# A four-layer graph network on one core: ScalarE's registers in one load, layer 3's sums a group later, layer 2's one-hot columns loaded

## Chip, cores and metric

One core of a Trainium2 chip runs the whole program in one launch. The metric is the device time of an execution in microseconds. The time before is the median of three executions.

## The reference, cut to what matters

There are 6250 nodes with 256 features each and 100000 edges sorted by their target node `dst`. Four layers follow each other, and each adds its result to `x`:

```python
h = relu(layernorm(x)); x = x + L0(h)   # attention over heads of a node, gathers of 6250 rows
h = relu(layernorm(x)); x = x + L1(h)   # sum over edges of (h @ W)[src] * norm, into dst
h = relu(layernorm(x)); x = x + L2(h)   # 8 heads: q[dst] . (k[src] + ep), softmax over the edges
                                        # of a target, sum of attn * v[src]; then a feed-forward
h = relu(layernorm(x)); x = x + L3(h)   # 8 heads: leaky(a_src[src] + a_dst[dst] + a_edge),
                                        # softmax over the edges of a target, sum of attn * xp[src]
```

The softmax of layers 2 and 3 needs a maximum and a denominator over all edges of one target.

## The kernel before

**Steps.** The sorted edges are walked in NS = 832 steps. A step is one block of 128 edges against one tile j of 128 target nodes; a block that crosses a tile's border takes two steps. `walk_tables` makes the tables of the walk: for each step its first edge, its tile, the bank of PSUM that sums the tile (tile number mod 4, times 512 columns), and the place in `acc` where the tile before it is put. They lie in `k.steps` as four rows of one value for each step (OWN, CLEAR, LAST, SLOT).

**One step of a sum.** GpSimd gathers the 128 source rows with an indirect DMA (L669 in layer 1, L1068 in layers 2 and 3). VectorE makes a one-hot matrix `sel` of edges against nodes by comparing `iota` with `drel` (L706, L1221), four steps at a time. TensorE multiplies it with the gathered or weighted rows into the step's bank (L750, L1281). ScalarE copies the previous tile's bank to `acc` (L799, L1369) and clears the bank after next (L784, L1334). A step waits for the clear of a bank and for the sum two steps back, so the four banks go round.

**Registers.** The banks and places differ from step to step, so ScalarE and TensorE read them from `k.steps` into registers with `offsets` (L631), four steps of one row at a time. ScalarE needs three rows (LAST, SLOT, CLEAR) and so makes three loads of four values every four steps.

**Layer 1** (`layer1_edges`) also writes what the later layers use again: the transposed one-hot matrices in bf16 (`one_hot_rows`, L686: `selb` is turned on TensorE, copied to `turned` on VectorE and stored by SyncE's queue), and the edge parts.

**Layers 2 and 3** (`attention_edges`, called as "e2" with `scored` true and as "e3") work on groups of G = 16 steps; there are 52 groups. Each engine runs its own stream, written out by hand in ticks: `ticks` unrolls 32 ticks into one turn of a loop, and at tick u an engine does what is due for the step u minus a lag. The lags are: load of the transposed one-hot at 0, its use on TensorE (L1302 or L1307) at 5 and 6, layer 2's scores on VectorE (L1237, L1250, L1255) at 7 to 10, the chain of the maximum at ticks 6 to 15 of the next group (`maxima`: eight small steps on VectorE with transposes on TensorE between them and one exp on ScalarE, `e_drop`), the exp of the logits at tick 0 after it (L1358), the weights `wgt` and `sel` on VectorE at 34 (L1221, L1224), and the sums on TensorE at 32 + LATE = 38. Before a group's first sum VectorE multiplies the open bank by a factor `fac` (L1213, "scaled" below) which corrects for a maximum that rose; it stands at tick 6 in VectorE's stream, waits for all sums of earlier groups, and TensorE's sums of the group wait for it. The gathered rows lie in a ring of U = 32 steps which `wgt` frees; `sel` and `wgt` lie in rings of 16. Each engine does its stream strictly in order, so a wait holds up everything behind it.

In layer 3, TensorE also runs two matmuls on zeros ahead of each sum (FILL = 2, `idle`, L1279), and looks up `a_dst` with three matmuls for each step (L1307), one for each of three bf16 parts. In layer 2, the rings lie in the room of `xr` (the rows of x, 6272 KB), which is stored to `rows_kept` ahead and loaded back behind the stage. In layer 3 they have a tile of their own (`le_room`) and `xr` stays.

## Time and profile before

| | us |
|---|---|
| median of 3 executions (5541.88 to 5553.52) | 5547.8 |
| the profiled execution | 5557.91 |
| its span | 5556.1 |
| TensorE busy | 3654.7 (66%) |
| VectorE busy | 3300.9 (59%) |
| GpSimd busy | 2913.2 (52%) |
| ScalarE busy | 2283.5 (41%) |
| mean granted TensorE clock | 0.860 |

No engine is busy throughout: the program is a row of stages, and three of them are edge walks. By the times of their first and last gathers and sums, layer 1's lies at 578 to 1662 us, layer 2's at 1909 to 3530 and layer 3's at 4145 to 5409. In the rows below, PE is TensorE's matmuls, PEld its weight loads, DVE VectorE, ACT ScalarE, POOL GpSimd and SP SyncE; a "q" behind a name is the engine's queue of register and DMA-issuing instructions. "issue" is waiting that the profile puts down to no other engine. A group's mean is of the time of one instruction.

### The profile page before, as it was taken

How to read it: one execution, taken by the hardware profiler on the slowest of the kernel's cores; microseconds unless marked ns; L12 is line 12 of the kernel's file. 1: busy time of each engine (PE TensorE's matmuls, PEld its weight loads, DVE VectorE, ACT ScalarE, POOL GpSimd, SP SyncE). 2: the span in 40 equal slices, each digit the busy share in tenths (PEclk: the TensorE clock that was granted, in tenths of full speed). 3: DMA queues.
4: the chain of work that ended last, by engine and by line, in shares of the span. 5: the costliest groups of instructions: out<-in, count | busy, mean ns of one | idle time of the engine just before them, and what ended most of it. 6: DMA issues, size and time to landing. Idle time of an engine off the chain costs nothing. (4 is left out here: it accounts for less than half of the span.)

```text
span 5556.1 us, 101114 instructions
## 1 busy us (share of the span) xinstructions
PE 3654.7 (66%) x18328; PEld 2616.0 (47%) x18329; DVE 3300.9 (59%) x7103; ACT 2283.5 (41%) x6607; POOL 2913.2 (52%) x2871
## 2 busy tenths in 40 slices
PE   1033677777773877666666667489977777777770
PEld 0022455554552744444444444279964555555540
DVE  6434455555556588888888788362225555555559
ACT  2123445545542134444444444433334444444443
POOL 2143677777760265555555555140017666666646
PEclk9976899999886878888888898699988988888895
DMA  4321556566552465565555556200024444444431
GB/s 128 86 70 59 146 167 170 166 168 169 166 162 77 128 178 163 171 168 163 169 168 168 160 167 169 84 1 0 0 78 127 119 118 117 117 119 120 118 80 46
DMA packets 488061, 687.82 MB, mean 124 GB/s; under 512 B 196723, under 2 KB 361937, under 8 KB 487597
## 3 DMA queue, kind: packets, MB, share of 16 engines
q0 software_dynamic: 154832, 464.50, 30.5%
q1 hardware_dynamic: 333020, 221.40, 13.4%
q14 instruction: 183, 1.49, 0.1%
q8 instruction: 26, 0.43, 0.0%
HBM read 591.76 MB, written 95.43 MB: 124 GB/s over the span
## 5 line engine op out<-in xcount | busy, mean ns | idle before, releaser
L1068 POOL DMA_INDIRECT e_got<-t_kv,srct x832 | 905.6, 1088 | 674.5 <-DVE xr L1224 480.4
L1068 POOL DMA_INDIRECT e_got<-t_xp,srct x832 | 857.2, 1030 | 368.0 <-issue 239.3
L1369 ACT ACTIVATE acc<-e_sum x1664 | 646.5, 389 | 981.6 <-PE e_sum L1281 681.4
L669 POOL DMA_INDIRECT l_got<-t,srct x832 | 823.7, 990 | 253.6 <-PE l_sum L750 133.8
L750 PE MATMUL l_sum<-l_got,l_sel 128*128 128x256 f32 x1664 | 627.7, 467 | 290.6 <-DMA l_got<-t,srct 258.6
L1281 PE MATMUL e_sum<-xr 128*128 128x264 f32 x1664 | 597.4, 467 | 151.1 <-ACT e_sum L1334 110.6
L1334 ACT ACTIVATE e_sum<-e_zeros 128x264 f32 (+1 forms) x1672 | 653.6, 391 | 24.6 <-POOL e_zeros L1064 21.8
L1281 PE MATMUL e_sum<-le_room 128*128 128x264 f32 x1664 | 589.3, 440 | 0.0
L1302 PE MATMUL e_pq<-acc,xr 128*128 x1664 | 534.7, 453 | 72.9 <-DVE xr L1250 62.4
L799 ACT ACTIVATE acc<-l_sum x832 | 318.1, 382 | 539.1 <-PE l_sum L750 508.7
L1279 PE MATMUL e_sum<-e_idle 128*128 128x248 bf16 x1664 | 353.6, 299 | 244.4 <-ACT e_sum L1334 121.4
L750 PEld LDWEIGHTS l_sum<-l_got,l_sel 128*128 128x128 f32 x1664 | 284.0, 213 | 452.0 <-issue 447.9
L1281 PEld LDWEIGHTS e_sum<-xr 128*128 128x128 f32 x1664 | 319.1, 216 | 297.3 <-issue 255.1
L1302 PEld LDWEIGHTS e_pq<-acc,xr 128*128 128x128 f32 x1664 | 361.8, 229 | 204.5 <-issue 141.9
L719 DVE CAST l_turned<-l_pr 128x512 bf16<-128x512 f32 x208 | 143.8, 691 | 333.3 <-PE l_pr L768 308.5
L1063 POOL MEMSET e_idle<- 128x512 bf16 x2 | 1.0, 524 | 637.3 <-POOLq L1758 430.5
L784 ACT ACTIVATE l_sum<-l_zeros 128x256 f32 (+1 forms) x836 | 320.0, 383 | 11.5 <-POOL l_zeros L665 11.4
L1250 DVE TENSOR_TENSOR xr<-xr,e_pq 128x512 f32<-128x512 f32 x416 | 278.7, 676 | 66.8 <-PE e_pq L1302 56.6
L1237 DVE TENSOR_TENSOR xr<-e_got,xr 128x1024 f32<-128x1024 f32 x208 | 253.5, 1219 | 105.0 <-DMA e_got<-t_kv,srct 104.9
L1281 PEld LDWEIGHTS e_sum<-le_room 128*128 128x128 f32 x1664 | 292.7, 220 | 17.3 <-issue 0.3
L1279 PEld LDWEIGHTS e_sum<-e_idle 128*128 128x128 bf16 x1664 | 120.9, 103 | 365.1 <-issue 314.5
L596 PE MATMUL p_pj_t<-ident,p_pj_z 128*128 128x128 f32 x392 | 82.5, 296 | 305.4 <-ACT p_pj_z L569 303.6
(288 smaller groups left out, 6726.2 us busy)
## 6 DMA issues: line engine op xcount, KB each, us to landing
e_selt<-one_hot_rows SPq DMA_DIRECT2D x416, 128.0 KB, 2.9
l_ef<-in_edge_attr_dram SPq DMA_DIRECT2D x832, 32.0 KB
one_hot_rows<-l_turned SPq DMA_DIRECT2D x208, 128.0 KB
l_got<-t,srct POOLq DMA_INDIRECT x832
layer_edge_part<-l_ep SPq DMA_DIRECT2D x52, 256.0 KB
xr<-layer_edge_part SPq DMA_DIRECT2D x52, 256.0 KB, 3.8
e_got<-t_kv,srct POOLq DMA_INDIRECT x832
e_got<-t_xp,srct POOLq DMA_INDIRECT x832
```

Source lines behind the costliest of these rows:

```text
L669: pool.indirect_dma_start(got[:, t % R, :], None, table, bass.IndirectOffsetOnAxis(k.src[:, t:t + 1], 0)).then_inc(s_got[t % R], 16)
L750: nc.tensor.matmul(banks[:, ds(at[0][u % 4], D)], sel[:, u % 8, :], got[:, u % R, :], start=False, stop=True, skip_group_check=True).then_ ...
L784: clear = lambda at: nc.scalar.activation(banks[:, at], zeros[:, :], ACT.Copy).then_inc(s_clear, 1)
L799: nc.scalar.activation(k.acc[:, ds(at[1][u % 4], D)], banks[:, ds(at[0][u % 4], D)], ACT.Copy).then_inc(s_acc, 1)
L1068: pool.indirect_dma_start(got[:, t % U, :], None, table, bass.IndirectOffsetOnAxis(k.src[:, t:t + 1], 0)).then_inc(s_got[t % U // 4], 16)
L1237: nc.vector.tensor_tensor(prod[:, slot % 8:slot % 8 + 4, :].rearrange("p s (h c) -> p s h c", h=H), got[:, slot:slot + 4, 0:D].rearrange(" ...
L1250: nc.vector.tensor_tensor(two, two, pq[:, m * 512:m * 512 + 2 * D], ALU.mult).then_inc(s_mul, 1)
L1279: nc.tensor.matmul(banks[:, ds(own_bank[0][a % 4] + AW, 512 - AW)], idle[:, 0:P], idle[:, 0:512 - AW], start=False, stop=True, skip_group_ ...
L1281: nc.tensor.matmul(banks[:, ds(own_bank[0][a % 4], AW)], sel[:, a % 16, :], wgt[:, a % 16, :], start=False, stop=True, skip_group_check=Tr ...
L1302: last = nc.tensor.matmul(pq[:, 2 * n * D // 2:2 * n * D // 2 + D], one_hot, k.acc[:, ds(tile + AW, D)], start=True, stop=True)
L1334: clear = lambda at: nc.scalar.activation(banks[:, at], zeros[:, :], ACT.Copy).then_inc(s_clear, 1)
L1369: nc.scalar.activation(k.acc[:, ds(at[1][r % 4], AW)], banks[:, ds(at[0][r % 4], AW)], ACT.Copy).then_inc(s_acc, 1)
```

## The change

- `k.steps` becomes 3 x 832 wide. Its first row holds, for each step, the three values that ScalarE needs side by side, and the new `evictions` loads the twelve of four steps in one call. A row PART holds the tile times 24 for layer 3's lookup.
- Layer 1 stores `selb` too, the one-hot columns in bf16, to `one_hot_columns` (one more DMA of 128 KB for four steps on SyncE's queue), and VectorE waits for the store of the same buffer before it writes `selb` again.
- Layer 2 no longer makes `sel` on VectorE. SyncE loads it in bf16 from `one_hot_columns` at lag 24, and ScalarE copies it to float32 at lag 33. TensorE's sums wait for that copy too. LATE goes from 6 to 8.
- Layer 3: LATE goes from 6 to 24, the rings of `sel` and `wgt` from 16 to 32 steps, and "scaled" moves with it to tick 8, a group later; `fac` gets two buffers. The two idle matmuls are gone. One matmul of 24 columns takes the place of the three lookups, and VectorE adds the three parts with a reduction (one more instruction a group). The larger rings lie in `xr`, which is stored ahead of the projection and loaded back behind the stage.
- In layer 2 some small tiles move into the room of `xr`.

```diff
-OWN, CLEAR, LAST, SLOT = 0, 32, 64, 96
+EVICT, OWN, SLOT, PART = 0, 32, 64, 96
+IN_ACT, IN_PE = 4, 4
...
+def evictions(nc, k, s):
+
+    v = offsets(nc, k.steps[EVICT:EVICT + 1, ds(s * 3, 3 * IN_ACT)], mybir.EngineType.Activation, (NT - 1) * AW)
+    return [a if n % 3 == 1 else nc.s_assert_within(
+        a, 0, (BANKS - 1) * 512, skip_runtime_bounds_check_because="a bank's number, two bits") for n, a in enumerate(v)]
...  layer1_edges
                         sp.dma_start(k.selt_dram.ap()[:, ds(f * (4 * P), 4 * P)], turned[:, n, :]).then_inc(s_put[n], 16)
+                        sp.dma_start(k.selb_dram.ap()[:, ds(f * (4 * P), 4 * P)],
+                                     selb[:, n, :, :].rearrange("p s c -> p (s c)")).then_inc(s_put[n], 16)
...
                         wait(dve, s_row, f - 1)
+                        wait(dve, s_put[u // 4 % 2], (it * (U // 8) + u // 8) * 32)
...
-                    if u % 4 == 0:
-                        for n, row in enumerate((LAST, SLOT, CLEAR)):
-                            at[n] = offsets(nc, k.steps[row:row + 1, ds(s, 4)], mybir.EngineType.Activation,
-                                            (NT - 1) * AW if row == SLOT else (BANKS - 1) * 512)
+                    if u % IN_ACT == 0:
+                        at[0] = evictions(nc, k, s)
+                    last, slot, clean = at[0][3 * (u % IN_ACT):3 * (u % IN_ACT) + 3]
...  attention_edges
-    U, LAG, LATE = 2 * G, 40, 6
+    U = 2 * G
+    LATE, RING = (8, 16) if scored else (24, 32)
+    LAG = -(-(U + LATE + 1) // 4) * 4
...
+                    if scored and (q := quad(it, u, U - 8)):
+                        f, slot, t = q
+                        n = slot // 4 % 4
+                        wait(sp, s_sel, f - 3)
+                        sp.dma_start(selb[:, n, :], k.selb_dram.ap()[:, ds(f * (4 * P), 4 * P)]).then_inc(s_selb[n], 16)
...
-                            nc.vector.tensor_tensor(per_step(lg[:, par, :]), last_cols(par),
-                                                    per_step(pq[:, par * 512:par * 512 + FW]), ALU.add).then_inc(s_stat, 1)
+                            nc.vector.tensor_reduce(
+                                per_step(lg[:, par, :]),
+                                pq[:, par * 512:par * 512 + 3 * FW].rearrange("p (s m h) -> p s h m", m=3, h=H), AX.X,
+                                ALU.add).then_inc(s_stat, 1)
+                            own(b, "parts")
+                            nc.vector.tensor_tensor(per_step(lg[:, par, :]), per_step(lg[:, par, :]), last_cols(par),
+                                                    ALU.add).then_inc(s_stat, 1)
...
-                    if g := group(it, u, LATE, 2):
+                    if g := group(it, u, LATE % G, 2 + LATE // G):
...
-                        wait(dve, s_mm, t - 12)
+                        wait(dve, s_mm, t + 4 - RING)
+                        if not scored:
+                            nc.vector.tensor_tensor(
+                                sel[:, slot % RING:slot % RING + 4, :], k.iota[:, :].unsqueeze(1).to_broadcast([P, 4, P]),
+                                k.drel[:, ds(t, 4)].unsqueeze(2).to_broadcast([P, 4, P]), ALU.is_equal)
...  TensorE
+                        if a % 4 == 0 and scored:
+                            pe.wait_ge(s_sel, it * QB + a // 4 + 1)
...
-                        for n in range(FILL if not scored else 0):
-                            nc.tensor.matmul(banks[:, ds(own_bank[0][a % 4] + AW, 512 - AW)], idle[:, 0:P],
-                                             idle[:, 0:512 - AW], start=False, stop=True, skip_group_check=True)
...
-                                    for part_ in range(3):
-                                        last = nc.tensor.matmul(pq[:, o:o + H], one_hot,
-                                                                a_dst[:, ds(tile * H + part_ * (NT * H), H)],
-                                                                start=(part_ == 0), stop=(part_ == 2))
+                                    o = slot // G * 512 + (slot % G + n) * 3 * H
+                                    last = nc.tensor.matmul(pq[:, o:o + 3 * H], one_hot, a_dst[:, ds(tile, 3 * H)],
+                                                            start=True, stop=True)
...  ScalarE
+                    if scored and (q := quad(it, u, U + 1)):
+
+                        f, slot, t = q
+                        n = slot // 4 % 4
+                        act.wait_ge(s_selb[n], 16 * (it * 2 + (u - U - 1) // G + 1))
+                        wait(act, s_mm, t + 4 - RING)
+                        nc.scalar.activation(sel[:, slot % RING:slot % RING + 4, :].rearrange("p s c -> p (s c)"),
+                                             selb[:, n, :], ACT.Copy).then_inc(s_sel, 1)
...  gnn_kernel, layer 3
+                        sp.dma_start(k.x_dram.ap(), xrv).then_inc(s_keep3, 16)
                 row_stats(nc, "p16", k, None)
                 project(nc, "p17", k, xrv, ACT.Relu, [(w3t, None, AW, None, [(0, AW, t_xp)], None),
...
-            with nc.sbuf_tensor("le_room", [P, ROOM], F32) as room:
-                attention_edges(nc, "e3", k, t_xp, 0, a_parts, room[:, :])
+            attention_edges(nc, "e3", k, t_xp, 0, a_parts, xrv)
...
-            load(nc, "ld5", [(b3[:, :], spread(bias3)), (g3[:, :], spread(gamma3)), (be3[:, :], spread(beta3))])
+            load(nc, "ld5", [(xrv, k.x_dram.ap()), (b3[:, :], spread(bias3)), (g3[:, :], spread(gamma3)), (be3[:, :], spread(beta3))])
```

## Rows read from the trace of the kernel before

**Rows 1.** Windows by stage: length, busy us of PE, PEld, DVE, ACT, POOL (instructions), clock, DMA share, GB/s

```profile
578.00:1662.00 1084.00, 803.13 (x3744) 560.02 (x3744) 558.99 (x1248) 541.70 (x1669) 823.97 (x833) 0.90 0.60 167
1909.00:3487.00 1578.00, 1082.28 (x3654) 718.57 (x3654) 1308.21 (x2248) 661.44 (x1901) 903.79 (x831) 0.85 0.60 169
4145.00:5369.00 1224.00, 910.72 (x6072) 620.33 (x6072) 639.92 (x1574) 545.90 (x1695) 856.29 (x831) 0.87 0.44 120
5369.00:5409.00 40.00, 30.54 (x168) 19.24 (x168) 18.48 (x39) 24.45 (x78) 0.95 (x1) 0.94 0.05 9
```

**Rows 2.** Costliest groups: layer 1's gathers (busy us, mean ns, idle before)

```profile
L669 POOL DMA_INDIRECT l_got<-t,srct x832 | 823.7, 990 | 253.6 <-PE l_sum L750 133.8
```

**Rows 3.** Waits in layer 2, 2000 to 3400 us: total, times, longest

```profile
POOL e_got L1068 <- DVE xr L1224: 444.7, 180, 5.8
ACT e_ex L1358 <- issue: 91.4, 22, 4.9
DVE xr L1237 <- DMA e_got<-t_kv,srct: 77.5, 64, 2.3
DVE xr L1221 <- ACT e_ex L1358: 53.8, 22, 3.1
```

**Rows 4.** Groups by line of layer 2: VectorE's sel, ScalarE's bf16 copy

```profile
L1221 DVE TENSOR_TENSOR xr<-iota,drel 128x512 f32<-128x512 f32 x208 | 141.2, 679 | 56.0 <-ACT e_ex L1358 56.0
L1348 ACT ACTIVATE xr<-e_selt 128x512 f32<-128x512 bf16 x208 | 129.6, 623 | 29.3 <-PE e_pq L1302 26.3 <-DMA e_selt<-one_hot_rows 2.9
```

**Rows 5.** Timeline of layer 2: start, duration of sel and wgt on VectorE

```profile
2602.39 0.68 DVE L1221 TENSOR_TENSOR xr<-iota,drel 128x512 f32<-128x512 f32 x1
2602.99 1.25 DVE L1224 TENSOR_TENSOR xr<-e_got,e_ex 128x1056 f32<-128x1056 f32 x1
```

**Rows 6.** DMA queue of instructions, 2000 to 3400 us: packets, MB, share

```profile
q14 instruction: 120, 0.98, 0.2%
```

**Rows 7.** The same queue in layer 3, 4240 to 5360 us

```profile
q14 instruction: 8, 0.07, 0.0%
```

**Rows 8.** Register loads at L631: ns min/median/max, first and last start

```profile
L631 ACTq TENSOR_LOAD <-steps x522: 309/479/494, 701.9 to 1597.9; - x174
L631 ACTq FUSED_REGOPS  x500: 46/52/52, 701.9 to 1597.8; - x167
L631 PEldq TENSOR_LOAD <-steps x174: 329/332/346, 702.4 to 1596.5; - x174
L631 DVEq TENSOR_LOAD <-steps x104: 302/308/549, 1959.1 to 5389.5; - x104
```

**Rows 9.** Waits in layer 3, 4240 to 5360 us: total, times, longest

```profile
DVE e_sum L1213 <- PE e_sum L1281: 171.9, 21, 8.3
POOL e_got L1068 <- DVE le_room L1224: 128.8, 46, 5.0
DVE e_sum L1213 <- ACT e_sum L1334: 125.2, 26, 7.8
```

**Rows 10.** Groups by line of layer 3: gathers, fill matmuls, sums

```profile
L1068 POOL DMA_INDIRECT e_got<-t_xp,srct x832 | 857.2, 1030 | 368.0 <-issue 239.3 <-DVE le_room L1224 128.8
L1279 PE MATMUL e_sum<-e_idle 128*128 128x248 bf16 x1664 | 353.6, 299 | 244.4 <-ACT e_sum L1334 121.4 <-issue 80.8 <-DVE e_sum L1213 38.3
L1281 PE MATMUL e_sum<-le_room 128*128 128x264 f32 x1664 | 589.3, 440 | 0.0
```

**Rows 11.** Timeline of layer 3 around one "scaled": start, duration

```profile
4610.84 1.09 PE L1281 MATMUL e_sum<-le_room 128*128 128x264 f32 x2
4613.36 0.44 DVE L1213 TENSOR_TENSOR e_sum<-e_sum,e_fac 128x264 f32 x1 [8.26 <-PE e_sum L1281]
4614.16 0.61 PE L1281 MATMUL e_sum<-le_room 128*128 128x264 f32 x2
```

**Rows 12.** DMA issues around layer 2: KB each, us from issue to landing

```profile
xr<-rows_kept SPq DMA_DIRECT2D x1, 6272.0 KB, 17.8
...
t_kv<-p_pj_b SPq DMA_DIRECT2D x46, 132.0 KB, 1.7
```

More of the change, by code:

```diff
@@ L42 @@
 RW = P + 3
-ROOM = 16 * (P + AW)
-FILL = 2
 KT = D // P
@@ L364, in _ @@
                 dve.wait_ge(s_ijback, 48)
-                bank = lambda row: nc.vector.tensor_scalar(row, row, BANKS - 1, 9, ALU.bitwise_and, ALU.logical_shift_left)
-                own, clear, last, slot = (k.steps[n:n + 1, :] for n in (OWN, CLEAR, LAST, SLOT))
-                v(nc.vector.tensor_scalar(own, all_j[OWN:OWN + 1, :], 0.0, None, ALU.add))
-                v(nc.vector.tensor_scalar(clear, all_j[CLEAR:CLEAR + 1, :], 2.0, None, ALU.add))
-                v(nc.vector.tensor_scalar(last, all_j[LAST:LAST + 1, :], 3.0, None, ALU.add))
-                v(nc.vector.tensor_scalar(slot, all_j[SLOT:SLOT + 1, :], float(AW), None, ALU.mult))
-                for row in (own, clear, last):
-                    v(bank(row))
+                evict = k.steps[EVICT:EVICT + 1, :].rearrange("p (s r) -> p r s", r=3)
+                own, slot, part = (k.steps[n:n + 1, 0:NS] for n in (OWN, SLOT, PART))
+                j_of = lambda n: all_j[n:n + 1, :]
+                v(nc.vector.tensor_scalar(evict[:, 0, :], j_of(EVICT), 3.0, None, ALU.add))
+                v(nc.vector.tensor_scalar(evict[:, 1, :], j_of(EVICT), float(AW), None, ALU.mult))
+                v(nc.vector.tensor_scalar(evict[:, 2, :], j_of(EVICT), 2.0, None, ALU.add))
+                v(nc.vector.tensor_scalar(slot, j_of(SLOT), float(AW), None, ALU.mult))
+                v(nc.vector.tensor_scalar(part, j_of(PART), float(3 * H), None, ALU.mult))
+                v(nc.vector.tensor_scalar(own, j_of(OWN), 0.0, None, ALU.add))
+                for row in (own, evict[:, 0, :], evict[:, 2, :]):
+                    v(nc.vector.tensor_scalar(row, row, BANKS - 1, 9, ALU.bitwise_and, ALU.logical_shift_left))
                 for c0 in range(0, NT + NC, NC):
@@ L445, in globals_of @@
     k.src = sb("srct", [P, NS], I32)
-    k.steps = sb("steps", [P, NS], I32)
+    k.steps = sb("steps", [P, 3 * NS], I32)
     walk = sb("walk", [P, NS], I32)
@@ L749, in body @@
                         pe.wait_ge(s_got[u % R], 16 * fills(it, u, U, R) + k.seen[u % R])
-                        nc.tensor.matmul(banks[:, ds(at[0][u % 4], D)], sel[:, u % 8, :], got[:, u % R, :], start=False,
+                        nc.tensor.matmul(banks[:, ds(at[0][u % IN_PE], D)], sel[:, u % 8, :], got[:, u % R, :], start=False,
                                          stop=True, skip_group_check=True).then_inc(s_mm, 1)
@@ L975, in attention_edges @@
         got = sb("got", [P, U, first + AW])
-        sel = part_of_room(16, P)
-        wgt = part_of_room(16, AW)
+        sel = part_of_room(RING, P)
+        wgt = part_of_room(RING, AW)
         if scored:
             prod, ep, tr = part_of_room(8, D), part_of_room(2, G * C), part_of_room(2, 4 * P)
-        else:
-            ae = sb("ae", [P, 2, FW])
+            part, run, mx, zeros = part_of_room(2 * P), part_of_room(P), part_of_room(P), part_of_room(AW)
+            lg, ex = part_of_room(2, FW), part_of_room(2, FW)
+            sel0 = part_of_room(P)[0:H, :]
+            selb = sb("selb", [P, 4, 4 * P], BF16)
+        else:
+            ae, sel0 = sb("ae", [P, 2, FW]), sb("sel0", [H, P])
+            part, run, mx, zeros = sb("part", [P, 2 * P]), sb("run", [P, P]), sb("mx", [P, P]), sb("zeros", [P, AW])
+            lg, ex = sb("lg", [P, 2, FW]), sb("ex", [P, 2, FW])
         selt = sb("selt", [P, 4, 4 * P], BF16)
-        idle = sb("idle", [P, 512], BF16)
         flags = sb("flags", [P, 2, RW])
-        lg = sb("lg", [P, 2, FW])
-        ex = sb("ex", [P, 2, FW])
-        part = sb("part", [P, 2 * P])
-        run = sb("run", [P, P])
-        mx = sb("mx", [P, P])
         cols = sb("cols", [P, 4, G])
@@ L1005, in attention_edges @@
         s_selt = [sem(f"sselt{n}") for n in range(4)]
+        s_selb, s_sel = [sem(f"sselb{n}") for n in range(4)] if scored else None, sem("ssel")
         s_key, s_mul, s_dot = sem("skey"), sem("smul"), sem("sdot")
@@ L1753, in _, with split3 @@
                     sp.wait_ge(s_out[n], 16 * len(range(n, NT, U)))
-def split3(nc, a, parts, n):
+def split3(nc, a, parts):
     with nc.semaphore("split3") as s_v, nc.Block() as block:
@@ L1761, in _ @@
             v = Chain(dve, s_v)
+            a3 = a.rearrange("p (t h) -> p t h", h=H)
             for m in range(3):
-                part = parts[:, m * n:(m + 1) * n]
-                v(nc.vector.tensor_copy(part, a))
-                v(nc.vector.tensor_tensor(a, a, part, ALU.subtract))
+                part = parts.rearrange("p (t m h) -> p t m h", m=3, h=H)[:, :, m, :]
+                v(nc.vector.tensor_copy(part, a3))
+                v(nc.vector.tensor_tensor(a3, a3, part, ALU.subtract))
 def denominators(nc, tag, k, rd):
@@ L1939, in _ @@
                         dve.wait_ge(s_w, KT)
+                with nc.Block() as block:
+                    @block.sync
+                    def _(sp):
+                        sp.dma_start(k.x_dram.ap(), xrv).then_inc(s_keep3, 16)
                 row_stats(nc, "p16", k, None)
```

79 lines of the change are left out of this document (38 added, 41 removed).

## The prediction, made before the changed kernel ran

> **What bounds the kernel now.** I read the windows by stage first, then the waits and the groups by line of each edge walk, and at last the timeline over one group of 16 steps. The windows [rows 1] show three walks of 832 steps with different limits.
>
> Layer 1 takes 1084 us, 1.30 us a step. GpSimd's gathers are busy 990 ns each and idle 253.6 / 832 = 0.305 us before each [rows 2], together 1.295 us a step or 1077 us. So the stage is GpSimd's pace, and 0.305 us is the gap of a queue that never really waits.
>
> Layer 2 takes 1578 us from first to last gather, 30.3 us for each of its 52 groups. GpSimd waits 444.7 us in a 1400 us stretch for VectorE's `wgt`, which frees the ring [rows 3]. VectorE is busy 1308 of 1578 us [rows 1], and nearly all the rest of its time is three waits: for gathers (77.5), for TensorE, and for ScalarE's exp (53.8) [rows 3]. VectorE is the bound. The wait for the exp is a matter by itself: ScalarE stands still 91.4 us in 22 pieces ahead of it, put down to "issue" [rows 3]. 1400 us hold 22 or 23 turns of the loop of two groups, so this is once a turn, at the loop's top, 4.2 us each. In the same stretch the DMA queue of instructions moved 120 packets; in layer 3, where no such piece is seen, it moved 8 [rows 6, 7].
>
> Layer 3 takes 1224 us, 23.5 us a group, and then 40 us for the last sums [rows 1]. Gathers at 1030 ns with the gap of 0.305 make 1.335 us a step, 21.4 us a group, 1111 us in all [rows 10]. The missing 113 us is GpSimd waiting for `wgt` (128.8 us with the gaps in it) [rows 9]. Who holds VectorE? "Scaled", at L1213: 171.9 + 125.2 = 297 us in 1120 us, 6.2 us a group, waiting for TensorE's sums or ScalarE's clears [rows 9]. In the timeline VectorE stands 8.26 us there while TensorE does six sums at 1.09 us the pair of matmuls, its slower clock level; at the faster it is 0.61 [rows 11].
>
> **Part 1, ScalarE's registers.** Now: three loads of 479 ns with 52 ns of address work each, 1.59 us for four steps [rows 8]. Does a load cost by instruction or by register? VectorE's load of one value takes 308 ns, TensorE's of four 332 [rows 8]: by instruction. I take one load of 531 ns with its address work, so 1.06 us less for four steps. Bounds: nothing saved (cost by register), or 1.1. None of it is on the path in layer 1, where GpSimd sets the pace and ScalarE is busy 542 of 1084 us [rows 1]; so 0 there. In layers 2 and 3 it is cover for what follows.
>
> The Trainium skill's page "Runtime: NRT & Kernel Launch" (Instruction fetch mechanics) puts such a load at about 200 ns a register even in bulk, though from HBM. By that estimate twelve registers would cost 2.4 us against the 1.59 us measured for the same twelve today, ScalarE would reach about 5 us of queue time in layer 1's four steps, and the sum would be up to 20 us higher. The rows speak against it.
>
> **Part 2, layer 2's one-hot columns.** VectorE loses 208 instructions of 679 ns [rows 4]; from start to start they cost 0.60 us, since the next starts under the end [rows 5]: 208 x 0.60 = -125 us (bounds -110 to -141). ScalarE gains 208 copies of the form of L1348, 623 ns [rows 4], 130 us; the loads that go give back 208 x 1.06 = 220 us. It is busy 661 of 1578 us [rows 1] and does the copy seven ticks before the sum that needs it, so I count the copy at 0. If that cover is gone (ScalarE stands behind the wait for `e_drop`), TensorE's sums come late, and since "scaled" waits for them, so does VectorE: at worst 0.62 us a quad, +130.
>
> The loop's top: ScalarE's turn loses 18 register loads and 18 address instructions (nine times three become nine) and gains eight copies with two waits each. It gets somewhat shorter and lies elsewhere, so the refetch of instructions may go. VectorE waits 53.8 us in 1400, 60 in the stage, for it [rows 3]; I take -45 (bounds 0 and -95, with the late gathers that follow each of them).
>
> What is late next? VectorE would come to 30.3 - 2.4 - 0.9 = 27.0 us a group. TensorE is busy 1082 / 52 = 20.8 us of it and GpSimd needs 16 x (1.088 + 0.305) = 22.3 (903.8 / 831 [rows 1]). Both are below, but VectorE will wait more often for them. I give back 40 us, about half of today's waits for gathers and TensorE (bounds 0 and 85). Moving LATE from 6 to 8 adds two ticks to the tail, +2, and lighter register loads take as much. The extra load of 128 KB for four steps lands on a DMA at 0.60 [rows 1]; SyncE issues it nine ticks ahead, over 15 us, and a wait for `s_sel` four quads back holds the later loads by at most two ticks. 0. Sum for layer 2: -130.
>
> The skill's same section says that an engine's instruction memory is a window of two pages of 256 instructions, and that a taken branch to a page outside stalls for a fetch. By that rule the stall goes only if the new turn lies in two pages, and any other engine's turn that now straddles them could get one. The trace agrees with the mechanism (120 packets against 8, 22 pieces once a turn). If it stays, the sum is 45 us higher.
>
> **Part 3, layer 3.** "Scaled" moves from tick 6 to tick 8 and a group later. TensorE must have done eight sums of its own after the last exchange instead of six, but at up to 0.61 us instead of 0.61 with two fills ahead of it (fills: 354 us busy [rows 10]), and with one lookup matmul in place of three. VectorE has more to do before it gets there: a second quad of `sel` and `wgt` (0.60 + 1.25 = 1.85 us, [rows 5]) and the start of the next chain, about 1.9 us. Today's 6.2 us should shrink to about 1. VectorE's group is then 23.5 - 6.2 + 1 = 18.3, plus the new reduction (384 columns; by L1224's 1056 in 1.25 us about 0.45): 18.8 us. That is under GpSimd's 21.4, which becomes the bound. I take 21.7 us, 1128 us for the stage: -96. Bounds: nothing gained; or GpSimd at layer 1's 1.295 us, 1077, -147. In the tail 18 more steps lie between the last `wgt` and its sum; at 0.7 us, less the stalls that go there too, +8 (0 to +14).
>
> The fills are taken out, and TensorE is then busy for a good half of the time instead of three quarters. The granted clock is 0.87 here with fills and 0.90 in layer 1 without any [rows 1]; I expect 0.75 to 0.85. Even all at the slower level, 16 sums are 17.4 us of 21.7, so alone this costs nothing.
>
> **Part 4, the rows of x.** The reload is 6272 KB with 17.8 us to landing [rows 12], ahead of everything in the final part: +18 (15 to 22). The store of the same size goes ahead of the projection; its first stores of `t_xp` stand behind it in SyncE's queue, and with four buffers the projection may stall a few us: +4 (0 to 12).
>
> **Part 5, layer 1 and the tables.** 208 more stores of 128 KB. A store of 132 KB lands in 1.7 us [rows 12], and the wait on VectorE has about 4 us before it bites; VectorE is busy half the time. DMA at 0.60 gets perhaps 0.05 more. I take +6 (0 to 40). The tables and `split3`: a few more small instructions, +2.
>
> **Sum.** -130 - 96 + 8 + 18 + 4 + 6 + 2 = -188 us, against the profiled execution 5557.9 - 188 = 5370. That execution was 10 us above the median of 5547.8, so the forecast is 5547.8 - 188 = 5360 us.
>
> **Rivals.**
>
> A. Layer 2 gives most of it back. Once VectorE is ahead, ScalarE's strict order (exp and `e_drop` between copies and clears), TensorE and the gathers hold it, and the loop's top stays. For: the other engines' needs are 20.8 and 22.3 of 27 us; against: today's waits on VectorE are only 15%. Layer 2 gains 60 instead of 130: 5430.
>
> B. Layer 3's hand-over only moves. VectorE waits as long at tick 8, or gathers get longer as VectorE gets denser (they are 1088 ns in layer 2). Layer 3 gains nothing: 5360 + 96 = 5456.
>
> C. Slower: TensorE's clock in layer 3. Without fills the clock falls to its slower level most of the time, and a sum and every exchange in the chain double. VectorE waits at tick 8 for eight sums at about 1.5 us with lookups between them, 12 us less 3.8 of its own work: a stall of 8.2, 26 us a group, +130 instead of -96: 5586. All other parts make -92, so this decides from 25.5 us a group on. For it: the fills cost TensorE 354 us and stand in this stage alone. Against: layer 1 runs at 0.90 without them.
>
> D. DMA traffic. 27 MB more written in layer 1 and read in layer 2. If layer 1's gathers get as long as layer 2's (1088 against 990 ns): 832 x 0.098 = +82, 5442.
>
> E. The loads cost by register and save nothing: +10, 5370.
>
> **Chances.** Forecast 0.60 (its own range 5270 to 5440), A 0.17, B 0.10, C 0.06, D 0.04, E 0.03. Only C is slower; a sum of A, B and D together would be about no change. Faster by over 0.2% (what a measurement can tell from no change) 0.91, within it 0.03, slower 0.06. The range 5260 to 5470 takes in A, B and D, and leaves out C and the case where both walks reach their far ends.
>
> **What would show it.** Layer 2: window 1448 us; no "issue" pieces of 4 us ahead of L1358, few instruction packets. Layer 3: L1213's wait under 60 us in all, GpSimd's idle time near 0.305 us each, window near 1128, clock 0.75 to 0.85. Register loads on ScalarE: a third as many, each under 0.6 us. Layer 1 within 1 to 10 us of 1084. Wrong would be: L1213 still over 4 us a group, a clock under 0.7 in layer 3, or ScalarE's copies late for TensorE (waits of L1281 for L1348's kind).

## The result and the profile after

The kernel after takes 5348.8 us (median of 4 runs, 5345.5 to 5363.2) against 5545.8 us for the kernel before, run beside it: ratio 0.965, 95% interval [0.963, 0.967]. The forecast was 5360 us. The profiled executions took 5557.9 and 5348.7 us, 209 us apart; the medians are 197 us apart, and the forecast's sum was -188.

The windows by stage answer to [rows 1]: length, busy us of PE, PEld, DVE, ACT and POOL with their instructions, granted clock, DMA share, GB/s. In order: layer 1, layer 2, its tail, layer 3, its tail.

```profile
570.00:1655.00 1085.00, 803.55 (x3723) 560.99 (x3723) 559.00 (x1240) 547.87 (x1662) 831.56 (x832) 0.89 0.67 191
1909.00:3331.00 1422.00, 1013.04 (x3651) 714.82 (x3652) 1177.35 (x2047) 749.65 (x2099) 911.63 (x832) 0.90 0.70 206
3331.00:3371.00 40.00, 28.73 (x94) 15.62 (x94) 18.41 (x34) 29.72 (x91) 1.18 (x1) 0.91 0.11 30
3987.00:5138.00 1151.00, 789.67 (x2807) 504.05 (x2807) 672.02 (x1626) 531.31 (x1672) 897.85 (x832) 0.72 0.46 127
5138.00:5187.00 49.00, 34.26 (x107) 18.32 (x106) 17.50 (x38) 31.73 (x102) 0.83 (x1) 0.90 0.04 7
```

From first to last gather, layer 1 took 1076.0 us and now takes 1084.7 (+9), layer 2 took 1578.1 and now 1422.1 (-156), layer 3 took 1224.2 and now 1151.2 (-73). Layer 3's tail grew from 40 to 49 us, and what follows it by 13, of which the reload of x is a transfer of 17.3 us. Layer 1 began 8.5 us earlier (570.2 instead of 578.7); this is not put down to the change, since kernels below that are the same as after up to there began it anywhere from 570.2 to 576.3.

The groups by line of the kernel after (busy us, mean ns of one, idle before): the gathers of layers 2, 3 and 1, answering to [rows 2, 10].

```profile
L1084 POOL DMA_INDIRECT e_got<-t_kv,srct x832 | 912.9, 1097 | 510.8 <-DVE xr L1246 303.9 <-issue 206.9
L1084 POOL DMA_INDIRECT e_got<-t_xp,srct x832 | 899.0, 1080 | 253.6 <-issue 253.6
L678 POOL DMA_INDIRECT l_got<-t,srct x832 | 832.4, 1001 | 253.6 <-issue 151.2 <-PE l_sum L763 102.4
```

In layer 3 GpSimd waits for nobody now: 1080 + 305 ns is 1.385 us a step, 1152 us for 832. So the stage is at GpSimd's pace, as forecast, but the gather has become 50 ns longer than before [rows 10].

The waits of layer 2 from 2000 to 3300 us (total, times, longest) and the DMA queue of instructions in the same stretch, answering to [rows 3, 6]:

```profile
POOL e_got L1084 <- DVE xr L1246: 286.1, 145, 3.4
...
DVE xr L1259 <- DMA e_got<-t_kv,srct: 144.8, 56, 3.6
...
PE e_sum L1302 <- DVE e_sum L1234: 75.1, 46, 3.1
```

```profile
q14 instruction: 9, 0.07, 0.0%
```

The pieces of 4 us at the loop's top are gone, with 9 instruction packets in 1300 us instead of 109 in the same stretch of the kernel before. VectorE's wait for gathers has grown to 145 us in 1300: it and GpSimd now wait for each other in turn. In layer 3 from 4080 to 5130 us, answering to [rows 9], "scaled" holds nobody up any more and VectorE waits for gathers:

```profile
POOL e_got L1084 <- issue: 230.6, 757, 0.3
DVE e_lg L1117 <- DMA e_got<-t_xp,srct: 195.8, 46, 5.6
```

ScalarE's register loads, answering to [rows 8] (ns min/median/max):

```profile
L633 ACTq TENSOR_LOAD <-steps x674: 769/786/1287, 571.2 to 5182.6; - x169
L633 ACTq FUSED_REGOPS  x607: 52/52/80, 619.4 to 5125.1; - x152
L633 DVEq TENSOR_LOAD <-steps x104: 303/307/552, 1962.0 to 5161.5; - x104
```

On ScalarE twelve values take 786 ns in one load, against 479 for four [rows 8]: the cost goes neither by instruction nor by register alone. From these two, each further value costs 38 ns and the load itself some 0.33 us, an estimate for ScalarE; VectorE's one value takes 307. So four steps save 3 x 479 - 786 = 651 ns and two address instructions of 52, 0.76 us, where the forecast had 1.06.

### The profile page after: what moved, and what is told of

The parts are those of the page before. It is cut to its first block and busy times, and to the rows that moved or that the text cites. A ratio compares the mean times of both kernels' runs of the same rounds, so it can differ in the third digit from the quotient of the medians.

```text
span 5346.9 us, 90958 instructions
## 1 busy us (share of the span) xinstructions
PE 3467.7 (65%) x15000; PEld 2495.7 (47%) x15001; DVE 3201.2 (60%) x6949; ACT 2379.8 (45%) x6815; POOL 2970.1 (56%) x2869
## 5 line engine op out<-in xcount | busy, mean ns | idle before, releaser
L1302 PE MATMUL e_sum<-xr 128*128 128x264 f32 x3328 | 1278.9, 508 | 311.7 <-DVE e_sum L1234 122.4
L1084 POOL DMA_INDIRECT e_got<-t_xp,srct x832 | 899.0, 1080 | 253.6 <-issue 253.6
L678 POOL DMA_INDIRECT l_got<-t,srct x832 | 832.4, 1001 | 253.6 <-issue 151.2
L1302 PEld LDWEIGHTS e_sum<-xr 128*128 128x128 f32 x3328 | 699.3, 237 | 510.7 <-issue 417.1
L1323 PE MATMUL e_pq<-acc,xr 128*128 x1664 | 512.8, 438 | 118.6 <-DVE xr L1272 103.7
L1353 ACT ACTIVATE e_sum<-xr 128x264 f32 (+1 forms) x836 | 328.3, 393 | 15.0 <-POOL xr L1080 14.8
L1353 ACT ACTIVATE e_sum<-e_zeros 128x264 f32 (+1 forms) x836 | 327.1, 392 | 7.1 <-POOL e_zeros L1080 7.0
L1272 DVE TENSOR_TENSOR xr<-xr,e_pq 128x512 f32<-128x512 f32 x416 | 276.6, 674 | 13.0 <-PE e_pq L1323 6.7
L1246 DVE TENSOR_TENSOR xr<-e_got,e_ex 128x1056 f32<-128x1056 f32 x208 | 261.4, 1257 | 0.0
L1246 DVE TENSOR_TENSOR xr<-e_got,xr 128x1056 f32<-128x1056 f32 x208 | 258.7, 1244 | 0.0
L1277 DVE TENSOR_REDUCE xr<-xr 128x32 f32<-128x1024 f32 x208 | 250.8, 1206 | 0.2
```

The source lines that it names most:

```text
L678: pool.indirect_dma_start(got[:, t % R, :], None, table, bass.IndirectOffsetOnAxis(k.src[:, t:t + 1], 0)).then_inc(s_got[t % R], 16)
L1084: pool.indirect_dma_start(got[:, t % U, :], None, table, bass.IndirectOffsetOnAxis(k.src[:, t:t + 1], 0)).then_inc(s_got[t % U // 4], 16)
L1246: nc.vector.tensor_tensor(wgt[:, slot % RING:slot % RING + 4, :].rearrange("p s (h c) -> p s h c", h=H), got[:, slot:slot + 4, first:].rea ...
L1272: nc.vector.tensor_tensor(two, two, pq[:, m * 512:m * 512 + 2 * D], ALU.mult).then_inc(s_mul, 1)
L1302: nc.tensor.matmul(banks[:, ds(own_bank[0][a % IN_PE], AW)], sel[:, a % RING, :], wgt[:, a % RING, :], start=False, stop=True, skip_group_ ...
L1323: last = nc.tensor.matmul(pq[:, 2 * n * D // 2:2 * n * D // 2 + D], one_hot, k.acc[:, ds(tile + AW, D)], start=True, stop=True)
```

## The experiments

All ratios are to the kernel before, run beside each kernel; its own median lay between 5542.6 and 5556.5 us. The stages are from first to last gather, of one profiled execution each.

| kernel | us | ratio, 95% interval | layer 1 | layer 2 | layer 3 |
|---|---|---|---|---|---|
| before | 5545.8 | 1 | 1076.0 | 1578.1 | 1224.2 |
| after | 5348.8 | 0.965 [0.963, 0.967] | 1084.7 | 1422.1 | 1151.2 |
| loads_only | 5384.5 | 0.970 [0.968, 0.971] | 1072.0 | 1482.3 | 1153.9 |
| loads_moved | 5425.4 | 0.976 [0.975, 0.978] | 1076.3 | 1526.2 | 1152.6 |
| three_loads | 5409.1 | 0.975 [0.972, 0.977] | 1086.1 | 1464.9 | 1150.1 |
| turn_in_place | 5354.4 | 0.964 [0.962, 0.966] | 1082.9 | 1422.4 | 1142.5 |
| turn_moved | 5385.1 | 0.969 [0.967, 0.971] | 1087.2 | 1456.0 | 1149.3 |
| e2_sel_dve | 5410.0 | 0.975 [0.974, 0.977] | 1084.1 | 1485.4 | 1146.9 |
| e3_late8 | 5378.7 | 0.970 [0.968, 0.971] | 1082.6 | 1433.6 | 1182.9 |
| e3_fill | 5371.1 | 0.969 [0.967, 0.970] | 1083.8 | 1426.5 | 1165.7 |
| e3_sel_act | 5334.3 | 0.962 [0.960, 0.963] | 1082.4 | 1430.8 | 1133.9 |
| small3 | 5342.4 | 0.962 [0.960, 0.963] | 1084.7 | 1429.8 | 1152.6 |
| small3_act | 5274.1 | 0.949 [0.948, 0.951] | 1085.4 | 1432.5 | 1075.9 |
| split_ops | 5224.4 | 0.941 [0.940, 0.942] | 1052.1 | 1426.2 | 1070.1 |

Layer 2's walk came out between 1422 and 1434 us in eight kernels in which it has the same loads, copies and place; differences of 10 us there are read as nothing. Layer 3's came out between 1142.5 and 1151.2 us in the four that have all of the change there (after, turn_in_place, turn_moved, e2_sel_dve).

### The loads alone (loads_only)

The kernel before with `evictions` in place of the three calls of `offsets`. Layer 2's small tiles move into the room of `xr`, as in the change, since the wider `k.steps` needs their place.

```diff
-                            for n, row in enumerate((LAST, SLOT, CLEAR)):
-                                at[n] = offsets(nc, k.steps[row:row + 1, ds(s - r % 4, 4)], ...)
+                            at[0] = evictions(nc, k, s - r % 4)
```

> The kernel before with one part of the change alone: ScalarE's twelve values in one load, in all three walks (a few small tiles of layer 2 lie in the room of xr, so that the larger table fits). Theory 1 (the stall at the top of layer 2's loop is a refetch of ScalarE's instructions, and the shorter turn ends it): the 4 us pieces ahead of the exp L1358 go, the instruction queue falls from 120 to about 10 packets in 1300 us, layer 2's gather window 1578 -> about 1500. Layer 1 stays (GpSimd's pace), layer 3 gains 10 to 40 by earlier clears. Total 5430 to 5480. Rival (the loads are off the path everywhere, the stall is something else): within 15 us of before, 5547, pieces still there.

This edit alone gives most of the gain, 3.0 of the 3.5%, far more than was expected of it (5430 to 5480 us in all): -96 us in layer 2 and -70 in layer 3. The path can be read at ScalarE. It copies a bank to `acc` in every step, and the burst of loads stood ahead of every fourth copy, as idle time of up to 1.6 us that no engine ends. ScalarE's waits from 2000 to 3300 us (total, times, longest), in the kernel before:

```profile
ACT acc L1369 <- issue: 113.7, 110, 1.6
```

And in loads_only:

```profile
ACT acc L1374 <- issue: 55.7, 196, 0.9
```

In layer 3, from 4250 to 4950 us, TensorE's waits for ScalarE's clears fell from 69.3 us in 69 pieces to 40.5 in 46. So the waits for the loads stood in the trace of the kernel before, though not what they cost. Layer 3's gathers in this kernel stand at the same pace as after, though sums, rings, lookups and idle matmuls are all those of before:

```profile
L1074 POOL DMA_INDIRECT e_got<-t_xp,srct x832 | 901.4, 1083 | 253.6 <-issue 253.0 <-DVE le_room L1230 0.6
```

### The other way round, and the loop's place (three_loads, turn_in_place, turn_moved, loads_moved)

three_loads is the kernel after with its twelve values fetched by three loads of four. turn_in_place puts waits that are always met into ScalarE's turn in layer 2 (PAD), turn_moved has the same turn and more such waits ahead of the loop (MOVE), so that the turn lies elsewhere in the program. loads_moved does the same to loads_only.

```diff
+                for n in range(MOVE if scored else 0):
+                    act.wait_ge(s_clear, 1)
                 def body(it, u):
+                    for n in range(PAD if scored and not isinstance(it, int) else 0):
+                        act.wait_ge(s_clear, 1)
```

> The changed kernel with three loads of four values in place of one of twelve, from the same table. Theory 1: ScalarE's turn in layer 2 gets longer than it was before, the refetch at the loop's top comes back (over 100 instruction packets in layer 2), layer 2's window 1422 -> 1480 to 1520; layer 3, which GpSimd bounds, stays within 15 us. Total 5410 to 5460. Rival (load time is hidden, no refetch): 5349 within 15.

> The changed kernel with some 38 waits that are already met (17 to 35 ns each) strewn into ScalarE's turn in layer 2, so the turn is longer than that of the kernel before. Theory 1 says that only where the turn lies counts: here it still fits its window, so 1 us more a turn on ScalarE, off the path, instruction packets near 10, total 5345 to 5365. Rival (the number of instructions in the turn or ScalarE's queue time is what costs): layer 2 grows by 60 us or more, here as in the next kernel.

> The same padded turn, with 60 more met waits once ahead of the loop, so that the same loop starts 60 instructions later. Theory 1 (refetch when the turn reaches into a third page): the instruction queue goes over 100 packets in layer 2, the 4 us pieces come back at the loop's top, layer 2's window grows by 60 to 110 us, total 5410 to 5460. Rival: equal to the kernel without the shift within 10 us, as 60 waits once cost about 2 us.

> The kernel before with one load of twelve values, plus met waits of ScalarE ahead of layer 2's loop (60 instructions) and in its turn (64), so that the turn lies where the kernel before had it and is again longer than before; nothing else. One load alone gave 5384.5 us, -96 in layer 2's gathers (1578 to 1482) and -70 in layer 3's (1224 to 1154). Theory 'refetch does most of layer 2's 96': about 120 instruction packets in 1300 us of layer 2 come back, ScalarE stands 4 us at each loop top, and layer 2 takes 1540 to 1560; layer 3 stays at 1154: total 5440 us (5425 to 5460). Rival 'the time of the loads does it': the packets come back but layer 2 stays under 1505, total under 5407. In both layer 3's 70 us stay, since its turn was never refetched; if they go too, the 70 us were a matter of place and not of the loads.

The queue of instructions from 2000 to 3300 us (packets, MB, share), in turn_moved:

```profile
q14 instruction: 119, 0.97, 0.2%
```

And in turn_in_place:

```profile
q14 instruction: 9, 0.07, 0.0%
```

The same turn with the same waits brings 119 packets in the one place and 9 in the other. With them ScalarE stands still at the loop's top 18 times for 57.1 us in 1300 (first row below), and the walk takes 1456.0 instead of 1422.4 us: the place alone costs 34 us. The longer turn itself costs nothing in turn_in_place. On the side of the kernel before, the comparison is loads_moved (second row, 115 packets) against loads_only: 1526.2 against 1482.3, 44 us; there the turn is moved and lengthened at once. So the stall is a matter of where the turn lies; whether its length counts too, by itself, was not tried. It was expected dearer in turn_moved, 60 to 110 us.

ScalarE's waits from 2000 to 3300 us (total, times, longest), in turn_moved:

```profile
ACT xr L1390 <- issue: 57.1, 18, 3.9
```

And in loads_moved:

```profile
ACT xr L1369 <- issue: 56.6, 16, 3.9
```

What loads_moved still gains in layer 2, 1578.1 to 1526.2, is then 52 us for the shorter loads. It is not all the loads' own time: a stall at the loop's top is shorter too, 3.5 us against 4.2 in the kernel before (83.0 us in 20 pieces), up to some 17 us in the 26 turns, and what makes it shorter was not separated. The expectation for loads_moved had 18 to 38 by the one theory and over 73 by the other; the truth lies between, both parts are about half. After the change the loads' own time is worth little in layer 2: three_loads has 118 packets, as expected, and takes 1464.9 us where 1480 to 1520 was expected, 9 more than turn_moved, which is within the 10 us read as nothing.

In layer 3 three_loads is not slower than the kernel after (1150.1 against 1151.2). So there are two ways to the same floor: the loads alone give 70 us, the later sum and its rings with three loads give 74, and both together 73.

### Layer 2's one-hot columns (e2_sel_dve)

The kernel after, but VectorE compares in layer 2 as before; the load, the copy and TensorE's wait for it are out, layer 1's stores stay.

> The changed kernel with layer 2's sel made on VectorE again, and neither loaded nor copied (layer 1 still stores the columns). Theory: VectorE bounds layer 2 and 208 x 0.60 us of it come back, less some waits: window 1422 -> 1520 to 1550, total 5450 to 5475. Rival (most of layer 2's gain was the refetch): total 5380 to 5400.

The total of 5410 us lies between the two expectations, and layer 2's walk is at 1485.4 us against 1422.1: taking 125 us of comparisons off VectorE is worth 63 us. loads_only says the same (1482.3). By the windows VectorE is busy 119 us less (1177 against 1296) and idle 56 us more. In 1300 us its waits for gathers grew from 108.9 in e2_sel_dve to the 144.8 shown above, and those for TensorE from 29 to 55. So about half was given back, to both engines.

### Layer 3's parts (e3_late8, e3_fill, e3_sel_act, small3, small3_act)

e3_late8 sums at LATE 8 with rings of 32. e3_fill puts the two idle matmuls back. e3_sel_act loads the one-hot columns in layer 3 too and lets ScalarE copy them. small3 is the kernel after with layer 3 as before except for the one load: LATE 6, a tile of its own, no store and reload of x. small3_act adds to small3 the copy by ScalarE, with LATE 8.

```diff
-    LATE, RING = (8, 16) if scored else (24, 32)
+    LATE, RING = (8, 16) if scored else (8, 32)        # e3_late8
...
-                    if scored and (q := quad(it, u, U + 1)):
+                    if q := quad(it, u, U + 1):        # e3_sel_act, ScalarE's copy; the load alike
```

> The changed kernel with LATE 8 instead of 24 in layer 3, rings still of 32 steps: the factor stands at the same tick 8 of VectorE's stream, but the sums follow their weights by 8 ticks and not by 24. Theory 2 (the gain in layer 3 comes from where the factor stands, two ticks and one quad of weights later, and from the fills and lookups that are gone; GpSimd then bounds): window 1151 within 20, tail about 10 us shorter, total 5335 to 5365. Rival (the group's delay is what counts: TensorE's sums have to wait for weights when they follow closely): VectorE's wait at the factor comes back with 3 us a group or more, total 5430 or more.

> The changed kernel with the two matmuls on zeros ahead of each sum put back in layer 3. Their price against the clock: granted clock 0.72 -> about 0.87. Theory 2: GpSimd bounds layer 3 either way, so little changes, 5345 to 5380, with some wait at the factor back. Rival (the fall of the clock costs the missing part of layer 3's gain): faster by 15 us or more, 5335 or less. Second rival (the fills were what held VectorE at the factor): slower by 50 us or more.

> The changed kernel with layer 3 treated as layer 2: sel loaded in bf16 and copied by ScalarE. Theory 3 (GpSimd's gathers get longer when they meet VectorE's large operations with both operands in SBUF, sel and wgt; 1080 ns after, 1030 before): without sel the gathers take 1000 to 1040 ns, layer 3's window 1151 -> 1085 to 1120, total 5280 to 5320. Rival (the gathers' length comes from the DMA traffic or the ring): mean 1080 or more, total 5345 or more.

> Layers 1 and 2 of the kernel after, layer 3 as before the change except for the one load: LATE 6, rings of 16 in a tile of their own, the two idle matmuls and three lookups, x neither stored nor loaded again. Theory 'layer 3's edit brings nothing that the one load doesn't': gathers in 1151 to 1157 us, tail 40 instead of 48.5, end 147 instead of 160, so 5348.8 - 9 - 13 and no stall of the projection: 5325 us (5315 to 5335), clock in layer 3 about 0.92. Rival 'the later sum carries part of the gain': layer 3's gathers over 1165 and the total at 5349 or more.

> The last kernel, and in layer 3 too the one-hot columns are loaded and copied by ScalarE (LATE 8, two buffers for the load). Theory 'the gathers set the pace and get shorter where VectorE has fewer large operations': layer 3's gathers take 1135 us as in the run with the same edit on the kernel after (1134), total 5308 us (5298 to 5320). Rival 'ScalarE's clears hold it': with one load alone VectorE waits 197 us in 1000 for a clear by ScalarE at the scaling, which each copy of 0.6 us ahead makes later; then GpSimd waits for VectorE's weights, layer 3 takes over 1160 us and the total is 5335 or more.

Layer 3's gathers (busy us, mean ns, idle before), in e3_late8:

```profile
L1084 POOL DMA_INDIRECT e_got<-t_xp,srct x832 | 930.7, 1119 | 253.6 <-issue 253.6
```

In e3_fill:

```profile
L1087 POOL DMA_INDIRECT e_got<-t_xp,srct x832 | 913.4, 1098 | 253.4 <-issue 253.4
```

In e3_sel_act:

```profile
L1084 POOL DMA_INDIRECT e_got<-t_xp,srct x832 | 881.7, 1060 | 253.6 <-issue 253.6
```

In small3_act:

```profile
L1090 POOL DMA_INDIRECT e_got<-t_xp,srct x832 | 823.8, 990 | 253.3 <-issue 253.3
```

All have GpSimd's bare gap of 253 us and no wait for another engine. e3_late8 and e3_fill are slower than the kernel after because their gathers are longer, not because GpSimd waits for the sums; the expectation for e3_late8 missed for that reason, and neither kernel tells what the later sum is worth. three_loads does. e3_sel_act took neither of its expected ways: gathers of 1060 ns, 1133.9 us and 5334 us in all lie between the theory (1000 to 1040 ns, 5280 to 5320 us) and its rival (1080 ns or more, 5345 us or more). small3 has layer 3's walk at 1152.6 us with the old sums, and everything behind its last gather takes 28 us less (181.0 against 209.0 us), since there is no reload and a shorter tail. By spans it is 10 us faster than the kernel after, where 24 were expected (5325 us, and 5342 came); it begins layer 1 7 us later and takes 8 us more in layer 2, and the intervals of the two ratios overlap. Its factor has two buffers, as after; loads_only, without them, has the same 1153.9. So layer 3's rearrangement gained hardly anything that the one load hadn't (1142.5 to 1151.2 us in the four kernels with all of it, 1152.6 to 1153.9 in the three with the one load alone), and cost 28 us at its end.

small3_act was expected at 5308 us and came at 5274. The rival (ScalarE's clears become late) fell, and the theory was too small: the gathers went to 990 ns, 40 less than before the change. The question left was why the length of a gather differs so much.

### What makes a gather long (split_ops)

POOL and DVE of the kernel after, layer 3, start, duration (us):

```profile
4400.90 0.95 POOL L1084 DMA_INDIRECT e_got<-t_xp,srct  x1 [0.30 <-issue]
4402.15 1.46 POOL L1084 DMA_INDIRECT e_got<-t_xp,srct  x1 [0.30 <-issue]
4403.91 1.46 POOL L1084 DMA_INDIRECT e_got<-t_xp,srct  x1 [0.30 <-issue]
...
4400.92 0.70 DVE L1243 TENSOR_TENSOR xr<-iota,drel 128x512 f32<-128x512 f32 x1
4401.54 1.25 DVE L1246 TENSOR_TENSOR xr<-e_got,e_ex 128x1056 f32<-128x1056 f32 x1
4402.71 0.68 DVE L1243 TENSOR_TENSOR xr<-iota,drel 128x512 f32<-128x512 f32 x1
4403.31 1.25 DVE L1246 TENSOR_TENSOR xr<-e_got,e_ex 128x1056 f32<-128x1056 f32 x1
```

The gather at 4402.15 starts while `wgt` runs, which ends at 4402.79, 0.64 us later; it takes 0.64 + 0.82 = 1.46. The one at 4403.91: `wgt` ends at 4404.56, 0.65 later, again 1.46. The one at 4400.90 starts 0.02 us ahead of a comparison, and takes the bare 0.95 although VectorE is busy all through it. Over 721 gathers of this stage the same holds with few exceptions: a gather takes 0.95 us, or until 0.82 us after the end of the VectorE operation that ran when it started, if that was an elementwise one with two operands in SBUF (`sel` and `wgt` above all, in layer 2 the key product). The stretch is 4100 to 5100 us: 188 of the 190 gathers longer than 0.98 us started under `wgt`, `sel` or the addition to the logits at L1122, and end 0.81 to 0.84 us behind it. Those that started under scans (most of which read PSUM), reductions, copies or nothing took 946 ns, but for a handful; so did, in layer 2 from 2000 to 3300 us, the 42 that started under the product at L1272, whose second operand lies in PSUM.

The Trainium skill has this as a rule (page "SBUF — State Buffer", section "Who interferes with whom"): VectorE and GpSimd share a pair of ports, and a VectorE instruction with two inputs in SBUF contends with a GpSimd instruction that reads SBUF. The traces agree on which operations count: 0.95 us without one, up to 2.04 us with one. They do not show the block in the other direction: of this stretch's `wgt`, the 124 that started while a gather ran took 1.25 us, the others 1.27. It bears on the forecast too, which took the gather's length from [rows 10] as given and had "gathers get longer" only in a rival.

split_ops is small3_act with the large operations cut by step, in layers 1 and 3; layer 2 is as it was.

```diff
-                        nc.vector.tensor_tensor(
-                            sel[:, u % 8:u % 8 + 4, :], k.iota[:, :].unsqueeze(1).to_broadcast([P, 4, P]), ...)
+                        for m in range(4):
+                            last = nc.vector.tensor_tensor(sel[:, u % 8 + m, :], k.iota[:, :],
+                                                           k.drel[:, ds(t + m, 1)].to_broadcast([P, P]), ALU.is_equal)
...
+                        w = 4 if scored else 1
+                        for m in range(0, 4, w):   # wgt of w steps
```

> The last kernel (layer 3 small, its one-hot columns copied by ScalarE), and VectorE's large operations cut into one for each step: in layer 1 the two comparisons that make the one-hot matrices (683 ns each for four steps become four), in layer 3 the weights (1248 ns become four of about 340). Layer 2 is left as it is. In the traces a gather that starts while VectorE runs such an operation, and only then, takes until 0.82 us after that operation's end; all others take 946 ns. Theory 'the gather waits for the end of the one operation that runs': with operations of 0.2 and 0.34 us it can wait at most 0.07 and 0.2 us, so the mean gather falls from 1002 to 950-965 ns in layer 1 (1085 us to 1042-1055) and from 990 to 950-970 in layer 3 (1076 to 1042-1058), no gather there is over 1200 ns, layer 2 stays at 1432, and the total is 5274 - 55 = 5219 us (5205 to 5240). Rival 'a gather needs a share of the port for as long as VectorE works': the sum of VectorE's time is the same or a little more, so the mean stays within 15 ns of 1002 and 990, and the total within 15 us of 5274 or above.

Its gathers of layers 3 and 1, and its operations:

```profile
L1092 POOL DMA_INDIRECT e_got<-t_xp,srct x832 | 818.0, 983 | 253.3 <-issue 253.3
L679 POOL DMA_INDIRECT l_got<-t,srct x832 | 799.7, 961 | 253.7 <-issue 177.8 <-PE l_sum L765 75.9
...
L1251 DVE TENSOR_TENSOR le_room<-e_got,e_ex 128x264 f32<-128x264 f32 x832 | 298.6, 424 | 0.7
...
L719 DVE TENSOR_TENSOR l_sel<-iota,drel 128x128 f32<-128x128 f32 x832 | 185.7, 284 | 4.7 <-issue 3.1 <-PE l_sum L765 1.1 <-PEq L1823 0.5
```

5224.4 us, where 5219 was expected: 50 us less than small3_act, though VectorE works more (640 instead of 559 us in layer 1). In layer 1 the gathers went from 1002 to 961 ns, 33 us, and no gather of layer 1 takes over 1.13 us. The rival, a share of the port for as long as VectorE works, had them within 15 ns of 1002, or longer. In layer 3 the mean alone would not tell, as 983 ns is within 15 of the 990; the longest gather does, 1.22 us instead of 2.04. The gain there is 6 us of the 18 to 34 expected: more gathers are longer than 0.96 us (197 instead of 134 in 1000 us), as four operations of 424 ns, where 340 was expected, 1.46 us from first start to last end, cover more time than one of 1248. Of the 50 us these two layers are 39; layer 2, which is as it was, took 6 less, within its spread.

## Why the prediction came out, and which of its steps did not

**The loads of the registers** were counted at nothing: cover, for ScalarE is busy less than half of the time. This is the step that failed, and the largest. loads_moved and loads_only against before show 52 us in layer 2 (with the shorter stall in it) and 70 in layer 3. ScalarE's exchange of a bank stands between two sums of TensorE; a burst of 1.59 us ahead of it delays clears, sums, and with them "scaled". That order of delays is argued from the code; what the traces show is each wait getting smaller: ScalarE's idle time ahead of the copy, TensorE's wait for clears, and "scaled"'s from 6.2 to 5.2 us a group. Busy share says nothing on that. That a load costs by instruction was wrong too, and was read from the loads of two engines, VectorE's one value and TensorE's four, of which the latter have a median of 506 ns in layer 2 of the kernel before: it was 786 ns, not 479, but this took only three tenths off a saving that was not counted at all.

**The loop's top**: -45 forecast, and 44 by loads_moved against loads_only (34 by turn_moved, after the change). Mechanism and size held: the pieces are gone, and the packets with them. That the new turn would lie well was a guess that came true; it could as well have cost those 34 us.

**Layer 2's comparisons**: -125 with 40 given back, -85 net; measured -60 to -63. The term given back was mis-sized: 62 to 65 instead of 40, where VectorE's waits for gathers and TensorE were foreseen but too small. For the copy on ScalarE nobody waits in the stretch of layer 2 (none of its 188 copies of 620 ns releases a wait), as forecast. The stage came to -156 instead of -130 because the loads' 52 us were missing and this was 25 too much. The split into 52, 44 and 60 goes by the order before, loads_moved, loads_only, after; taken from the other end, three loads cost the kernel after 43 us, 34 of them the stall by turn_moved.

**Layer 3**: -96 forecast, all of it for the later sum; -73 measured, and nearly all of it to be had by the loads alone. The bound that takes over (GpSimd) was named rightly. Its pace was mis-sized: 21.7 us a group forecast and 22.1 measured, as gathers of 1080 instead of 1030 ns cost 832 x 0.050 = 42 us, against which the forecast's 0.3 us a group of other losses did not come. That the gap to this floor was only 1.35 us a group (70 / 52), not the 6.2 of "scaled"'s waits, is why so small a repair closed it: loads_only still waits 5 us a group there, and GpSimd never notices. What ended VectorE's idle time before "scaled" in loads_only, 4100 to 5100 us (us, times; 45 groups):

```profile
  ACT e_sum L1340: 197.5, 38
  PE e_sum L1287: 38.4, 7
```

Rival B, as long gathers and no gain, was half right: its 1088 ns is nearly the 1080 measured.

**The clock without the idle matmuls**: 0.72 in layer 3, a little below the 0.75 to 0.85 expected, and above 0.7 where the forecast would have been in doubt. It cost nothing that shows: e3_fill, which has them, is at 0.81 there (0.87 was expected) and 14 us slower, and GpSimd, which sets the pace, waits for nobody at either clock. Rival C did not come.

**Small terms**: layer 1 +9 (+6 forecast), all in the gathers' 1001 instead of 990 ns; tail of layer 3 +9 (+8); reload and what is near it +13 (+18, with the transfer itself 17.3 against 17.8); the middle +0.6 (+6 with the store and the tables). Between the two profiled executions the sum is 21 us off: 26 too little in layer 2 and 23 too much in layer 3, and with them 10 of small terms and the 8.5 ahead of layer 1. By medians it is 9 off. It came so near by luck, because the errors in the two walks have opposite signs.

**Open**: why e3_late8, e3_fill and e3_sel_act have gathers of 1119, 1098 and 1060 ns. In 1000 us 200, 193 and 123 of their gathers are longer than 0.98 us, against 190 after, so it is again a matter of which gathers start under which operation and how early in it; what sets the phase of the two engines to each other was not tried. Why a stall at the loop's top costs 4.2 us in one kernel and 3.2 to 3.5 in others is open too.

## What to carry to other kernels

An engine with a low busy share can be the one that holds the chain: count its instructions between a release and the next one, the register loads and address work among them, not its share. Before giving gains to several edits of one stage, work out the floor of the engine that takes over; the first edit that reaches it takes all, and here the one load for three did in layer 3. Where GpSimd issues gathers beside VectorE, cut VectorE's operations on two SBUF operands small or give them to ScalarE; that was worth 118 us here (5342 to 5224 us from small3 to split_ops).

## What was not expected of the hardware

A gather waits for one VectorE operation only, the one that runs when it starts, and only if that one has two operands in SBUF; from its end the gather then takes 0.82 us. It is let in between two operations that follow each other closely, and it does not delay VectorE. A register load costs 479 ns for four values and 786 for twelve on ScalarE, and 307 for one on VectorE. The same loop body costs 34 us more in a walk of 26 turns by its place in the program alone (turn_moved: 119 packets of instructions against 9, ScalarE standing still for some 3.2 us a turn).
